# TensorE waits for its own last semaphore update at three places of each step of a graph layer

**Trace summary.** How to read it: one execution, slowest core, us unless ns; L and a number is a source line. 1 busy time by engine, 2 the same in 40 slices (tenths; PEclk the granted TensorE clock), 3 DMA queues, 4 the chain that set the end, 5 groups by cost and what they waited for, 6 DMA issues and landing times. The chain is left out here.

```text
span 3134.3 us, 36469 instructions
## 1 busy us (share of the span) xinstructions
PE 2022.5 (65%) x9261; PEld 1492.4 (48%) x9262; DVE 1639.2 (52%) x3677; ACT 943.9 (30%) x1507; POOL 1706.2 (54%) x1860
## 2 busy tenths in 40 slices
PE   8498886664765566466566666666565556667675
PEld 6366665543543444344454444444443445455454
DVE  7566665474655556444454444454443435455454
ACT  5222222253433334233233222232232213323222
POOL 3565556655455564645545545554555555656654
PEclk9788888786787677677787777887887778888888
DMA  7744446644444444445445545455455555556564
GB/s 256 168 136 126 124 114 199 184 137 124 135 137 122 121 132 123 126 130 134 133 132 144 135 130 142 134 140 149 135 147 145 149 144 144 157 139 176 154 172 130
DMA packets 296593, 451.33 MB, mean 144 GB/s; under 512 B 87393, under 2 KB 195028, under 8 KB 295874
## 3 DMA queue, kind: packets, MB, share of 16 engines
q0 software_dynamic: 87360, 242.89, 28.3%
q1 hardware_dynamic: 200028, 195.10, 21.8%
q10 hardware_dynamic: 8998, 10.96, 1.0%
HBM read 390.81 MB, written 62.13 MB: 145 GB/s over the span
## 5 line engine op out<-in xcount | busy, mean ns | idle before, releaser
L1385 POOL DMA_INDIRECT rows_g<-node_table,src_all x1563 | 1484.9, 950 | 733.8 <-issue 466.4
L1955 PE MATMUL psB<-rows_g,pick_e 128*128 128x260 f32 x3136 | 915.1, 450 | 178.2 <-issue 163.4
L1955 PEld LDWEIGHTS psB<-rows_g,pick_e 128*128 128x128 f32 x3136 | 697.5, 228 | 364.8 <-issue 237.8
L1809 ACT ACTIVATE pick_n<-local_row 128x1024 bf16<-128x1024 bf16 x196 | 207.1, 1057 | 1380.2 <-DMA W_ext<-in_L_gnn_W_dram 1078.1
L1495 DVE TENSOR_TENSOR hid<-psC,acc 128x512 f32<-128x512 f32 x117 | 80.9, 691 | 818.4 <-remote 652.8
L1462 DVE TENSOR_TENSOR rows_g<-rows_g,psD 128x2048 f32<-128x2048 f32 x196 | 446.3, 2277 | 0.0
L1397 POOL DMA_INDIRECT sent_dram<-xd_f,places x96 | 97.4, 1015 | 540.0 <-DVE places L1588 478.9
L1990 PE MATMUL psC<-W_f,xnT 128*128 x468 | 263.2, 691 | 164.8 <-DVE hid L1495 131.7
L1437 DVE TENSOR_TENSOR pick_e<-psD,slot_all 128x1024 f32<-128x1024 f32 x196 | 236.4, 1206 | 0.0
L2040 PE MATMUL psD<-W_f,hidT 128*128 x936 | 232.3, 393 | 0.0
L2040 PEld LDWEIGHTS psD<-W_f,hidT 128*128 128x128 f32 x936 | 189.3, 202 | 87.8 <-issue 66.6
(11 more groups left out here) (327 smaller groups left out, 2515.6 us busy)
## 6 DMA issues: line engine op xcount, KB each, us to landing
local_row<-local_dram SPq DMA_DIRECT2D x196, 256.0 KB
acc<-in_L_ffn_b_dram SPq DMA_DIRECT2D x117, 256.0 KB
rows_g<-node_table,src_all POOLq DMA_INDIRECT x1563
acc<-in_L_ffn_b_dram SPq DMA_DIRECT2D x125, 128.0 KB
xin<-sent_dram SPq DMA_DIRECT2D x117, 128.0 KB
set_dram<-xn SPq DMA_DIRECT2D x117, 128.0 KB
xnT<-xT_dram SPq DMA_DIRECT2D x96, 128.0 KB
xT_dram<-xT POOLq DMA_DIRECT2D x49, 128.0 KB
```

What stands on the lines that cost most here:

```text
L1385: pool.indirect_dma_start(out=rows_g[:, r, j], out_offset=None, in_=node_table, in_offset=bass.IndirectOffsetOnAxis(ap=src_all[:, g, j:j + ...
L1809: act.activation(pick_n[:], local_row[:, r], ACT.Relu, bias=1.0, scale=-1.0).then_inc(pick_n_ready, 1)
L1955: last = pe.matmul(ps_sum[s % 2][:, 0:AW], pick_e[:, s % SLOTS, j], rows_g[:, s % RING, j, 0:AW], start=(j == 0), stop=(j == EG - 1))
```

**Starting point.**

| | before |
|---|---|
| median of the runs | 3156.09 us |
| profiled execution | 3136.03 us, span 3134.3 us |
| granted clock, mean | 0.797 |
| PE busy | 2022.5 us (65%), 9261 instructions |
| DVE busy | 1639.2 us (52%) |
| ACT busy | 943.9 us (30%) |
| POOL busy | 1706.2 us (54%) |
| DMA | 451.33 MB, mean 144 GB/s |

**Computes.**

```python
h = (x @ W).reshape(N, H, C)
e = leaky_relu(a_src[src] + a_dst[dst])          # per edge
p = exp(e - segment_max(e, dst)[dst])
out = segment_sum(alpha[:, :, None] * h[src], dst)   # the aggregate
...
for e in range(E):                                # experts: up, gelu, down
    h = gelu(xn @ W1[e] + b1[e])
    y = y + (h @ W2[e] + b2[e]) * w_full[..., e, None]
```

**Change tried.** Ahead of the aggregate TensorE waits until the last semaphore that it raised before it is seen (`marks_seen`), behind the aggregate until `summed` is seen, and behind the up product, unless it is one of the last eight (dense) jobs, until `up_done` is seen. All three are raised by TensorE itself. Nothing else is changed.

```diff
+                    def marks_seen(s):
+                        if jobs_with(s - 2) and jobs_with(s - 2)[1] != "dense":
+                            pe.wait_ge(h_turned, jobs_with(s - 2)[0] + 1)
+                        elif jobs_with(s + 1) and jobs_with(s + 1)[1] == "block":
+                            pe.wait_ge(x_turned, turn_number[("job", jobs_with(s + 1)[0])] + 1)
+                        elif 3 <= s < PAIRS + 3:
+                            pe.wait_ge(kv_used, s - 2)
+                        elif s + 1 < NG:
+                            pe.wait_ge(picked, s + 2)
+
...
                             if s < NG:
+                                marks_seen(s)
                                 sums(s)
+                                pe.wait_ge(summed, s + 1)
...
                             if jobs_with(s):
                                 up(*jobs_with(s))
+                                if jobs_with(s)[1] != "dense":
+                                    pe.wait_ge(up_done, jobs_with(s)[0] + 1)
```

**Outcome.** Run time went up by 8.2%.

The changed kernel takes 3415.92 us (median of 10 runs, 3397.38 to 3430.66), the kernel before 3156.69 us beside it: a ratio of 1.0822, 95% interval 1.0794 to 1.0851, or 259 us more. In the changed kernel the lines from 1959 to about 2100, and so all products of TensorE behind the aggregate, have numbers that are 10 higher (the up products L1983 and L1990 are L1993 and L2000, the turns L2011 are L2021, the down product L2040 is L2050); the aggregate keeps L1955.

What follows compares the result with a forecast made beforehand. The prediction took a loop over GpSimd, TensorE and VectorE with ScalarE as the bound, no engine full, time lost to late TensorE updates. 3156 + 90 (held work) + 30 (restarts) gave about 3275 us, 80% between 3020 and 3400 us.

Steps and rivals of the forecast that it cites:

- Slower, because a wait cannot bring an update forward: At TensorE's added waits: they only take away work TensorE did ahead; slower by over 0.2%, chance 0.53.
- a queue in order: TensorE's semaphore updates drain slowly, in order, while GpSimd issues gathers; one was needed 17.1 us after the turns ended.
- The other side that the prediction named: Holding TensorE back lets crowded updates out; ScalarE's 1078.1 us shrink by a tenth or more, near 3040 us; faster 0.40.
- The cost of held work: Aggregate falls behind the late update's release: a third of ScalarE's 88 waits pay 3 us, some 90 us.
- The cost of restarts: Three TensorE drains and restarts a step, 0.3 us each, only in few stretches where TensorE leads: perhaps 30 us.

**Why the prediction was right on the side and wrong on the size.**

**The main cause.** TensorE's own semaphore updates are seen many microseconds late while GpSimd issues gathers by index, and each wait on TensorE's newest update holds TensorE until that update is seen. The work behind the wait, which TensorE used to run in the meantime, then falls behind the release. The numbers that show it: the three waits cost 259 us with the gathers, and 105 us when GpSimd moves the same bytes by plain transfers, where no hold on a late update is left; and with the same waits on updates one step older the kernel took 3158.47 us against 3150.18 (ratio 1.0011, 0.9979 to 1.0044). Of the 259 us, then, some 105 go with the draining and restarting of TensorE's stream and some 150 with late updates, if a restart is no dearer with the gathers than without. The profiles agree with this split: with the gathers TensorE's busy time grew by 104.6 us and its idle time by 190.8; with plain transfers its busy time grew by 106.7 us and its idle time not at all.

**Slower, because a wait cannot bring an update forward.** This side was right, with a chance of 0.53 against 0.40 for faster. The prediction read the lateness as a queue in order that drains slowly while gathers are issued, whatever TensorE does. With the waits, ScalarE's idle time ahead of the step that needs the picks' update went from 1379 to 1646 us instead of shrinking, and none of the three waits alone made the kernel faster. The other side that the prediction named, that TensorE's further instructions crowd the updates and holding it back would bring 3040 us, showed in none of the measured times. Whether single updates came any earlier was not measured, and that the queue is in order was not tested.

**The cost of held work: 90 us forecast, about 150 found.** This is the step that failed. The prediction took a third of ScalarE's 88 late waits and 3 us for each. ScalarE's waits are the wrong count, for the price is paid where GpSimd waits: over the whole run it stood 248 us longer ahead of its gathers for the aggregate (70.3, then 318.4 us) and 101 us longer for the places of the routing (478.9, then 580.3). In the first 24 of the 196 steps it is a closed loop: eight gathers, then the held aggregate, then the next gathers. There a step took 17.8 us instead of 13.3, and some 100 us were lost, restarts included; 1.1 us of the 4.4 a step are aggregates that ran longer (5.7 us on average against 4.6) at a lower granted clock (0.78 against 0.88). The prediction looked at steps from 1636 us on and at none of this stretch. It also priced only work held ahead of the aggregate. By itself the wait there cost 134 us; the wait behind the aggregate, by itself, cost 107 us and the wait behind the up product 50 us, and for those two the prediction had no term but the restart.

**The cost of restarts: 30 us forecast, up to about 105 found.** The size for one was right: three restarts at 0.3 us were forecast, and in an undisturbed step the three places took 0.22, 0.41 and 0.39 us more. In how many steps of this kernel they count was not measured by itself. The prediction took few, where TensorE leads; with plain transfers, where it leads nearly all the way, the three waits cost 105 us, and that TensorE's busy time grew as much with the gathers (104.6 us) speaks for more than 30 here too.

**Holds are not losses.** TensorE stood 1061 us in holds on its own updates, and the kernel lost 259 us. Before, TensorE lost 472 us between its own instructions at four lines (aggregate 163.4, turns of hidden values 129.2, picks 110.8, turns of a block 68.8, all put down to "issue", time in which it waited for nothing that the profile shows) and 286 us waiting for engines that waited for its own updates. Most of that is gone from the list with the waits, and TensorE's idle time in all rose only by the 190.8 us.

The Trainium skill, page "Perfetto Trace Analysis", section "Tensor Engine Instruction (MATMUL, LD_WEIGHTS)" under "Per-engine timelines", says that a matmul's reported end is estimated, and that pushing its update and the update's becoming visible to all engines come behind it, outside the reported span. This case's trace agrees: before the change, turns that ended at 2526.87 us by TensorE's row were seen by VectorE at 2543.93, and nothing in that row tells of it.

**What to carry to other kernels.**

When the readers of TensorE's results start many microseconds behind the end that its row shows (here 17.1 us in one step) and no other wait explains it, the update is late, and a TensorE that waits for its own newest update takes that lateness into its own stream; leave it running ahead, or remove what makes the updates late. The length of a hold is not its price: with one wait each, holds of 709, 956 and 804 us went with losses of 134, 107 and 50 us. The dearest was the one that held the work for which the next gathers waited. A wait on an update that is a step older cost nothing measurable here, so where a wait of an engine on itself is needed for safety, it should name the oldest update that will do.

**What the runs showed of the hardware that was not expected.**

Gathers by index and plain transfers of the same size from the same engine, on the same queue, differ in what they do to TensorE's updates: with the gathers VectorE waited 652.8 us for updates ahead of one of its steps by releasers that the profile does not name, with the plain transfers 14.1 us. The kernel took 2030.66 us with the plain ones instead of 3159.21, a ratio of 0.6435 (0.6408 to 0.6461). Not all of that need be the updates: a gather by index takes GpSimd 0.95 us and another 0.30 us until the next, a plain transfer 0.55 us and next to nothing, so that GpSimd's own time in the 1563 of them fell by 1088 us (busy 1484.9 to 845.3, "issue" 466.4 to 17.8), nearly the 1129 that the kernel gained. What part is prompt updates and what part quicker issuing was not separated.

In a run of gathers TensorE's instructions themselves can come at a crawl, too. In the kernel before, weight loads and matmuls in turn (start us, us, engine, line [idle before]):

```profile
1656.59 0.10 PEld L1944 LDWEIGHTS psA<-window,pick_n 128*128 128x128 bf16 x1 [2.69 <-issue]
1657.99 0.18 PE L1944 MATMUL psA<-window,pick_n 128*128 128x24 bf16 x1 [2.62 <-issue]
...
1659.40 0.18 PEld L1965 LDWEIGHTS psA<-ident,xin 128*128 128x128 f32 x1 [2.71 <-issue]
1660.79 0.37 PE L1965 MATMUL psA<-ident,xin 128*128 128x128 f32 x1 [2.62 <-issue]
```

They start 1.40 us apart, where the eight picks of an undisturbed step take 0.35 us together. This is what the "issue" time of TensorE is made of in this stretch. At the aggregate and the picks it fell from 163.4 and 110.8 us to 20.1 and 7.9 when TensorE waited for its updates. Why the instructions come at this rate was not tried.
